# Groupnorm and self-attention: every second head with its queries on the partitions

**Profiler page.** One profiled execution on the slowest core, in us unless ns is written; L12 is line 12 of the kernel. 1 busy time (PEld: TensorE's weight loads), 2 busy tenths in 40 slices (PEclk: granted clock), 3 DMA queues, 4 the chain that ended last, 5 costly groups with the idle time before them and its releaser, 6 DMA issues.

```text
span 3621.5 us, 102219 instructions
## 1 busy us (share of the span) xinstructions
PE 3501.7 (97%) x41808; PEld 2165.2 (60%) x41808; DVE 2590.2 (72%) x4436; ACT 2758.5 (76%) x4933; POOL 2469.8 (68%) x2108
## 2 busy tenths in 40 slices
PE   3899999999999999999999999999999999999998
PEld 2566666666666665665665666666665666666654
DVE  7777777777777777777777777677777777777664
ACT  4687877777777777777777777777877778777774
POOL 4577767666666776766766766676766766766765
PEclk7999999999999999999999999999999999999999
DMA  3122223323223222323223222222222222222221
GB/s 107 44 56 60 79 52 79 72 53 89 60 66 77 70 61 70 81 52 82 68 59 85 55 74 72 67 70 64 80 60 74 69 66 79 58 60 61 57 61 54
DMA packets 294356, 244.71 MB, mean 68 GB/s; under 512 B 169216, under 2 KB 267520, under 8 KB 293888
## 3 DMA queue, kind: packets, MB, share of 16 engines
q1 hardware_dynamic: 293888, 238.17, 25.7%
HBM read 69.74 MB, written 33.55 MB: 29 GB/s over the span
## 4 chain that ended last, share of the span: by engine, by line
PE 87%; DVE 9%; POOL 2%; DMA 1%; SPq 1%; issue 1%; ACT 0%; POOLq 0%; DVEq 0%; ACTq 0%
PE G L396 17%; PE M L434 12%; PE S L454 11%; PE S L455 11%; PE G L488 8%; PE G L424 8%; PE O L473 6%; PE O L477 6%; PE O L475 6%; DVE mx L857 3%; DVE mxp L865 1%; POOL plo L1176 1%; PE O L440 1%; DVE bnst L768 1%; DVE vb L843 0%
## 5 line engine op out<-in xcount | busy, mean ns | idle before, releaser
L1176 POOL TENSOR_TENSOR plo<-p,phi 128x512 f16<-128x512 f32 x2048 | 2411.5, 1185 | 1052.5 <-ACT p L730 1032.3
L857 DVE TENSOR_REDUCE mx<-M 128x1 f32<-128x512 f32 x2048 | 1392.4, 688 | 885.5 <-PE M L434 874.0
L730 ACT ACTIVATE phi<-S 128x512 f16<-128x512 f32 x2048 | 1224.7, 598 | 725.3 <-PE S L455 687.0
L730 ACT ACTIVATE p<-S 128x512 f32<-128x512 f32 x2048 | 1220.0, 596 | 0.0
L473 PE MATMUL O<-vb,phi 128*128 128x65 f16 x8192 | 953.4, 194 | 5.0 <-POOL plo L1176 3.7
L475 PE MATMUL O<-vb,phi 128*128 128x64 f16 x8192 | 954.4, 193 | 0.0
L477 PE MATMUL O<-vb,plo 128*128 128x65 f16 x8192 | 947.4, 193 | 0.0
L473 PEld LDWEIGHTS O<-vb,phi 128*128 128x128 f16 x8192 | 766.1, 97 | 261.1 <-POOL plo L1176 16.5
L475 PEld LDWEIGHTS O<-vb,phi 128*128 128x128 f16 x8192 | 757.1, 98 | 236.8 <-issue 0.3
L396 PE MATMUL G<-xh,wT 128*128 128x512 f16 x3072 | 792.4, 380 | 5.4 <-DVE xh L829 5.4
L434 PE MATMUL M<-qk 128*128 128x512 f16 x2048 | 779.9, 381 | 13.5 <-DVE mx L857 4.7
(11 more groups left out here) (102 smaller groups left out, 2017.0 us busy)
## 6 DMA issues: line engine op xcount, KB each, us to landing
qk<-qkhi SPq DMA_DIRECT2D x1024, 64.0 KB, 2.0
xin<-in_x_dram SPq DMA_DIRECT2D x64, 512.0 KB, 3.5
qk<-qklo SPq DMA_DIRECT2D x512, 64.0 KB, 2.0
yb<-in_x_dram SPq DMA_DIRECT2D x60, 512.0 KB, 4.3
out_dram<-yb SPq DMA_DIRECT2D x60, 512.0 KB, 2.9
qk<-mxs SPq DMA_DIRECT2D x256, 2.0 KB
oT<-in_L_conv_w_qkv_dram SPq DMA_DIRECT2D x12, 256.0 KB, 4.9
oT<-onh SPq DMA_TRANSPOSE x128, 3.2
```

The lines of the kernel that those rows point to most:

```text
L730: e = nc.scalar.activation(dst[:, s % RING, :], S[s % 2][:, :], ACT.Exp, bias=math.log(P_UNIT), scale=float(D) ** -0.5 / QK_UNIT ** 2)
L857: nc.vector.reduce_max(mx2[:, i % NT, i // NT:i // NT + 1], M[i % 2][:, :], AX.X).then_inc(reduced, 1)
L1176: nc.gpsimd.tensor_tensor(plo[:, s % RING, :], p32[:, s % RING, :], phi[:, s % RING, :], ALU.subtract).then_inc(plo_done, 1)
```

**Starting point.**

- time, median of 3: 3620.77 us
- profiled execution: time, span: 3623.29 us, 3621.5 us
- granted TensorE clock, mean: 0.991 of full speed
- busy share: PE, ACT, DVE, POOL: 97%, 76%, 72%, 68%
- mean busy share of the 16 DMA engines: main queue: 25.7%
- pairs of heads, steps: 64, 2048

**Task.**

```python
# x (16, 512, 32, 32) float32; 32 groups, 8 heads of d = 64, n = 1024 positions
x_norm = group_norm32(x, gamma, beta)                      # eps 1e-6
qkv = jnp.einsum('oc,bchw->bohw', w_qkv, x_norm) + b_qkv[None, :, None, None]
q, k, v = jnp.split(qkv, 3, axis=1)                        # each (b, 8, 64, 1024)
attn = jnp.einsum('bhdn,bhdm->bhnm', q, k) * d ** (-0.5)
attn = jax.nn.softmax(attn, axis=-1)
out = jnp.einsum('bhnm,bhdm->bhdn', attn, v).reshape(b, c, h, w)
return x + jnp.einsum('oc,bchw->bohw', w_proj, out) + b_proj[None, :, None, None]
```

**Change tried.** A pair has now 16 steps in place of 32. One head of a pair (KH) goes as before, with one bank S and one bank M in place of two each, and rings of two in place of four. The other head (QH) is taken in 8 units of 128 queries, one in two steps: its scores are made with the queries on the partitions, 1024 keys wide, into one two-bank tile F; VectorE reduces that tile to its negated maximum and scales it to a bias; ScalarE takes both exponentials from F with that bias; GpSimd subtracts; and two DMA transposes (float16 high and low part, 128x1024 each) turn the probabilities for the multiplication with the values, which follows two units later. `max_tile`, the transposed maxima and their placing remain for the KH head only. Keys are placed by DMA in one piece of 1024, and the steps of the laid-in work are numbered anew.

```diff
-        RING = 4
-        p32 = sb("p32", [P, RING, BANK], F32)
-        phi = sb("phi", [P, RING, BANK], F16)
-        plo = sb("plo", [P, RING, BANK], F16)
...
+        p32 = sb("p32", [P, 2, BANK], F32)
+        phi = sb("phi", [P, 2, BANK], F16)
+        plo = sb("plo", [P, 2, BANK], F16)
+        f32 = sb("f32", [P, N], F32)
+        fhi = sb("fhi", [P, 2, N], F16)
+        flo = sb("flo", [P, 2, N], F16)
+        fhiT = sb("fhiT", [P, 2, NT, P], F16)
+        floT = sb("floT", [P, 2, NT, P], F16)
+        fmx = sb("fmx", [P, 2], F32)
+        fbias = sb("fbias", [P, 2], F32)
...
-        S = [bank("S0"), bank("S1")]
-        M = [bank("M0"), bank("M1")]
...
+        S, M = bank("S"), bank("M")
+        F = ctx.enter_context(nc.psum_tensor("F", [P, N], F32))
...
+        LAG = 2
...
+        MAX_TILES = {t: (2 * (t - 7), 2 * (t - 7) + 1) for t in range(7, 15)}
+        MX_CAST_AT, MX_TR_AT, MX_COPY_AT = 15, 15, 0
...
+            def turn_hi(n):
+                wait(sp, f_hi, n + 1)
+                wait(sp, f_pv, n - 1)
+                sp.dma_start_transpose(fhiT[:, n % 2, :, :], fhi[:, n % 2, :]).then_inc(hi_turned[n % 2], 16)
+            def turn_lo(n):
+                wait(sp, f_lo, n + 1)
+                wait(sp, f_pv, n - 1)
+                sp.dma_start_transpose(floT[:, n % 2, :, :], flo[:, n % 2, :]).then_inc(lo_turned[n % 2], 16)
...
+            def max_tile(pair, i, bank, buffers=1):
+                t, half = tile_of(i)
+                wait(pe, reduced, STEPS * pair + i + 1 - buffers)
+                nc.tensor.matmul(bank[:, :], qk[:, pair % 2, KH, Q1, t * P:(t + 1) * P],
+                                 qk[:, pair % 2, KH, K1, half * BANK:(half + 1) * BANK],
                                  start=True, stop=True).then_inc(max_mm, 1)
...
+            def scores(s):
+                g, u = s // STEPS, s % STEPS
+                half, mt = u // NT, u % NT
+                wait(pe, exp_done, s)
                 if u == 0:
-                    wait(pe, mx_ready, at(MX_PLACED * HEADS, MX_PLACED * (head + 1)))
-                    if hd == 0:
-                        for group in (1, 2):
-                            wait(pe, lo_placed[group], at(LO_PLACED * PAIRS, LO_PLACED * (head // 2 + 1)))
+                    wait(pe, mx_ready, MX_PLACED * (g + 1))
                 q, k = slice(half * BANK, (half + 1) * BANK), slice(mt * P, (mt + 1) * P)
-                nc.tensor.matmul(S[s % 2][:, :], qk[:, par, hd, K1, k], qk[:, par, hd, Q1, q], start=True, stop=False)
-                nc.tensor.matmul(S[s % 2][:, :], qk[:, par, hd, K2, k], qk[:, par, hd, Q2, q],
+                nc.tensor.matmul(S[:, :], qk[:, g % 2, KH, K1, k], qk[:, g % 2, KH, Q1, q], start=True, stop=False)
+                nc.tensor.matmul(S[:, :], qk[:, g % 2, KH, K2, k], qk[:, g % 2, KH, Q2, q],
                                  start=False, stop=True).then_inc(scores_mm, 1)
-            def values(at, s):
-                head, u = s // HSTEPS, s % HSTEPS
-                par, hd, half, mt = head // 2 % 2, head % 2, u // NT, u % NT
+            def unit_scores(n):
+                g, m = n // UNITS, n % UNITS
+                wait(pe, f_exp, n)
+                if m == 0:
+                    wait(pe, k_hi, HI_PLACED * (g + 1))
+                    wait(pe, k_lo, LO_PLACED * (g + 1))
+                if m % 4 == 0:
+                    wait(pe, q_hi[m // 4], HI_PLACED * (g + 1))
+                    wait(pe, q_lo[m // 4], LO_PLACED * (g + 1))
+                for q, k in ((Q1, K1), (Q2, K2)):
+                    for half in range(HALVES):
+                        cols = slice(half * BANK, (half + 1) * BANK)
+                        mm = nc.tensor.matmul(F[:, cols], qk[:, g % 2, QH, q, m * P:(m + 1) * P],
+                                              qk[:, g % 2, QH, k, cols], start=(q == Q1), stop=(q == Q2))
+                mm.then_inc(f_mm, 1)
...
+            def weigh(o, hi, lo, v, start, stop):
+                nc.tensor.matmul(o, hi, v[:, 0:D + 1], start=start, stop=False, skip_group_check=True)
+                nc.tensor.matmul(o[:, 0:D], hi, v[:, VLO:VW], start=False, stop=False, skip_group_check=True)
+                return nc.tensor.matmul(o, lo, v[:, 0:D + 1], start=False, stop=stop, skip_group_check=True)
...
+            def unit_values(n):
+                g, m = n // UNITS, n % UNITS
+                j = m % 4
+                if j == 0:
+                    wait(pe, o_evac[QH], 2 * g + m // 4)
+                    wait(pe, v_ready, 2 * g + 2)
+                wait(pe, hi_turned[n % 2], 16 * (n // 2 + 1))
+                wait(pe, lo_turned[n % 2], 16 * (n // 2 + 1))
+                for mt in range(NT):
+                    mm = weigh(O[QH][:, j * (D + 1):(j + 1) * (D + 1)], fhiT[:, n % 2, mt, :], floT[:, n % 2, mt, :],
+                               vb[:, g % 2, mt, QH, :], j == 0 and mt == 0, mt == NT - 1)
+                mm.then_inc(f_pv, 1)
...
+            for g, b, p, t, s, n in steps():
+                has_next, next_but_one = g + 1 < ALL_PAIRS, g + 2 < ALL_PAIRS
+                if t % 2 == 0 and in_units(n):
+                    unit_scores(n)
+                if in_steps(s - 2):
+                    values(s - 2)
+                if in_steps(s):
+                    scores(s)
+                if t % 2 == 0 and in_units(n - 2):
+                    unit_values(n - 2)
+                tiles = MAX_TILES.get(t, ()) if has_next else ()
...
+            def exponentials(s):
+                wait(act, scores_mm, s + 1)
+                wait(act, pv_mm, s - 1)
+                for dst in (phi, p32):
+                    e = nc.scalar.activation(dst[:, s % 2, :], S[:, :], ACT.Exp, bias=math.log(P_UNIT), scale=SCALE)
+                e.then_inc(exp_done, 1)
+            def unit_exponentials(n):
+                shift = fbias[:, n % 2:n % 2 + 1]
+                wait(act, f_shift, n + 1)
+                wait(act, f_lo, n - 1)
+                wait(act, hi_turned[n % 2], 16 * (n // 2))
+                nc.scalar.activation(fhi[:, n % 2, :], F[:, :], ACT.Exp, bias=shift, scale=SCALE).then_inc(f_hi, 1)
+                wait(act, f_lo, n)
+                nc.scalar.activation(f32[:, :], F[:, :], ACT.Exp, bias=shift, scale=SCALE).then_inc(f_exp, 1)
...
+            def unit_maxima(n):
+                wait(dve, f_mm, n + 1)
+                nc.vector.tensor_reduce(fmx[:, n % 2:n % 2 + 1], F[:, :], AX.X, ALU.max, negate=True).then_inc(f_max, 1)
+                wait(dve, f_max, n + 1)
+                nc.vector.tensor_scalar(fbias[:, n % 2:n % 2 + 1], fmx[:, n % 2:n % 2 + 1], SCALE, math.log(P_UNIT),
+                                        ALU.mult, ALU.add).then_inc(f_shift, 1)
...
+                if in_steps(s):
+                    wait(pool, exp_done, s + 1)
+                    nc.gpsimd.tensor_tensor(plo[:, s % 2, :], p32[:, s % 2, :], phi[:, s % 2, :],
+                                            ALU.subtract).then_inc(plo_done, 1)
+                if t % 2 == 0 and in_units(n):
+                    wait(pool, f_exp, n + 1)
+                    wait(pool, lo_turned[n % 2], 16 * (n // 2))
+                    nc.gpsimd.tensor_tensor(flo[:, n % 2, :], f32[:, :], fhi[:, n % 2, :],
+                                            ALU.subtract).then_inc(f_lo, 1)
```

More of the change, by code:

```diff
@@ L49, in groupnorm_attention @@
     PAIRS = HEADS // 2
-    HSTEPS = HALVES * NT
-    PSTEPS = 2 * HSTEPS
-    STEPS = HEADS * HSTEPS
+    KH, QH = range(2)
+    STEPS, UNITS = HALVES * NT, NT
+    ALL_PAIRS = BATCH * PAIRS
+    SCALE = float(D) ** -0.5 / QK_UNIT ** 2
     WT = 4 * CT
@@ L162, in groupnorm_attention @@
             sem(n) for n in ("qk_mm", "qk_evac", "qk_hi", "qk_lo"))
-        hi_placed = [sem(f"hi_placed{i}") for i in range(4)]
-        lo_placed = [sem(f"lo_placed{i}") for i in range(4)]
+        k_hi, k_lo = sem("k_hi"), sem("k_lo")
+        q_hi = [sem("q_hi0"), sem("q_hi1")]
+        q_lo = [sem("q_lo0"), sem("q_lo1")]
         HI_PLACED, LO_PLACED = 4 * 16, 2 * 16
@@ L192, in wait @@
         def wait(eng, semaphore, count):
-            if isinstance(count, int) and count <= 0:
+            if count <= 0:
                 return
             eng.wait_ge(semaphore, count)
[L205 to L216, removed]
@@ L231, in groupnorm_attention @@
[L231 to L243, removed]
@@ L248, in behind, with slot_of, xs_of, bank_of @@
+        LAST_RES_AT = ((3, 1), (3, 3), (3, 5), (3, 7))
+        def is_key(group):
+            return group < HALVES
+        def slot_of(group):
+            return group % (HALVES + 1)
+        def xs_of(b, t):
+            return yb if b == 0 and t % 2 else xs
+        def bank_of(group):
+            return G[1 - group % 2]
         def behind(pos, steps):
@@ new lines, in place_keys_hi, with place_keys_lo @@
+            def place_keys_hi(pair):
+                wait(sp, qk_hi, 4 * pair + 2)
+                for hd in range(2):
```

(228 more changed lines are left out.)

564 lines of the change are left out of this document (212 added, 352 removed).

**Forecast.** TensorE was taken to bound the kernel in its steady state: 3621 us less 217 for the removed matmuls plus 60 for stalls gives 3464, say 3465 us, range 3405 to 3640.

**Effect.** New time over old: 1.0457, so slower.

The changed kernel takes 3788.23 us (median of 4 runs, 3783.66 to 3790.75) against 3621.64 us: ratio 1.0457, 95% interval 1.0439 to 1.0476. It is 4.6% slower. The predicted time was 3465 us, so 323 us are to be explained, which is 5.05 us for each of the 64 pairs.

What follows compares the result with a forecast made beforehand.

Steps and rivals of the forecast that it cites:

- The maximum matmuls of every second head go, 217 us of TensorE, and the floor is about 3400 us: On TensorE: 1024 of 2048 max_tile matmuls go, 217 us; all others keep number and width, leaving about 3400 us.
- VectorE's work is nearly kept, and the other engines fit into 6.6 us a unit: In each two-step unit: one 1024-wide reduction replaces two of 512; other engines must fit into 6.6 us, where 7.1 stood.
- The duration forecast for the new reduction: On VectorE: a 1024-wide reduction should cost about 1.2 us, by 688 ns for 512.
- Each instruction lasts as long as in the kernel before: Unstated: durations were taken from the kernel before, such as GpSimd's 1.2 us for 512 columns.
- Single banks S and M cost short stalls, 60 us for all: In steps with two maximum tiles: single banks S and M add short stalls, 60 us for all of these.
- The clock: The prediction has no term for a change of clock.
- The closed loop through the score tile F takes 5.2 us and fits: In a unit: matmuls 0.9, maximum and bias 1.5, exponentials 2.1, queueing up to 0.6; about 5.2 us with hand-overs, within 6.6.
- The transposes fill about 70% of the queue, and their slack of 4 us mostly holds: DMA: sixteen transposes a pair, 22 us, fill the queue some 70%; low parts have about 4 us slack, sometimes eaten.
- The strongest way to the other side: DMA queue becomes the bound: transposes nearer 2.5 us, 58 us a pair, about 3720 us; any slowdown over 0.2% had 0.23.

**Why the prediction was wrong.**

The main cause of the measured outcome: **VectorE's float16 splits and casts of tensors in SBUF stand still while a GpSimd instruction is in flight, and the change puts those waits on TensorE's path.** With GpSimd's subtractions cut to 64 columns and everything else kept, the changed kernel took 3476.7 us in place of 3788.2, 312 us less. The same cut gave the kernel before only 50 us (from 3622.9 measured beside it to 3572.9). So about 260 us of the change's cost is this exposure, against a loss of 167 us overall.

Point by point:

- *The maximum matmuls of every second head go, 217 us of TensorE, and the floor is about 3400 us.* The count was right (1024 in place of 2048). With GpSimd short in both kernels, the change makes the kernel 96 us faster (3572.9 to 3476.7), so the gain exists, less than half of it after the stalls of the new order.
- *VectorE's work is nearly kept, and the other engines fit into 6.6 us a unit.* This step failed. The duration forecast for the new reduction held (1.22 us for 1024 columns). But VectorE's work was taken as a mean over the pair of heads. Of the 16 maximum reductions of the head that goes as before, 15 start in the second half of a pair (its last 8 of 16 steps), and there VectorE is busy 85% of the time, against 57% in the first half. A second half takes 32.2 us in the mean and a first half 24.8, where the forecast gives 26.4 for each (6.6 us a unit, which spreads the kernel's start and end over the units): the first came out shorter, and the whole excess is in the second. With GpSimd short a second half took 27.6 us and a first half 24.4.
- *Each instruction lasts as long as in the kernel before.* The prediction took this without saying so, and it failed where VectorE stands behind GpSimd. The float16 split of the outputs went from 860 to 1777 ns, and the two casts of the maxima from 368 and 190 to 1130 and 1369 ns, though their sizes did not change. With GpSimd short they took 736, 171 and 208. The new GpSimd instruction lasts 2.14 us where the old one lasted 1.19; made in two halves, with the same result and 105 us more of GpSimd's time, the kernel took 3694.0 us, 94 less.
- *Single banks S and M cost short stalls, 60 us for all.* Mis-sized. TensorE waited 164 us for VectorE at M and 104 us for the casts of the maxima, where the kernel before had 5 and 24. The casts are followed at once by TensorE's transposition, and it stood for them 63 times, 1.6 us each. With one bank, each refill of M also waits for whatever VectorE has in front of the reduction. Cutting only the reduction of M to 64 columns gave 3568.2 us, 220 less, and brought these waits to 70 and 44 us. This and the GpSimd cut overlap: both free VectorE in the same half, and their sum would be more than the miss of 323 us.
- *The clock* was not in the sum, and so was taken to stay. The mean granted clock fell from 0.991 to 0.973. Behind one standstill of TensorE at the casts, in which it was busy 2.32 of 4.30 us, the next 7.6 us had a mean of 0.78 of 2.4 GHz, so a part of them was at the level of 1.2 GHz. Behind the like standstill one pair later (busy 3.06 of 5.00 us) it stayed at 1.00, so not every one brings it down. With GpSimd short the mean was 0.991 again. By these means 1.8% of 3788 us, some 68 us, is an estimate of this part, inside the 312.
- *The closed loop through the score tile F takes 5.2 us and fits.* TensorE waited only 4.3 us in the whole run for the exponentials of F.
- *The transposes fill about 70% of the queue, and their slack of 4 us mostly holds.* The slack is right: 3.1 and 3.3 us to landing, 32 us of waits. The 69% measured is in part luck. A transpose was forecast to fill the 16 engines for 1.4 us; the queue's share before and after (25.7% of 3621.5 us, 69.0% of 3788.6) puts it at about 1.6 us, an estimate, and the kernel's longer time hid that. In the run with GpSimd short, near the forecast time, the share was 76.5%.
- *The strongest way to the other side was a full DMA queue, at 3720 us.* Its direction came true and its reason did not. With transposes of an eighth the size the queue fell to 29% and the time was 3780.6 us. (Its own terms, 16 transposes of 2.5 us on top of 26% of 57, add up to 55 us a pair and not to 58.) The slack is real but small: moving the outputs' split and its two transposes three steps earlier raised the wait for the turned low parts from 32 to 156 us and the time to 3837.9 us.

The 3476.7 us with GpSimd short lie 12 us from the forecast of 3465, but not by its terms: there the change gained 96 us and not 157 (217 less 60), and 50 us more came off waits that the kernel before had already.

The Trainium skill has the mechanism: "SBUF — State Buffer", section "SBUF: two separate sides", says that VectorE and GpSimd take a pair of SBUF ports in turn, each for a whole instruction, where VectorE runs in a two-port mode or has two inputs in SBUF. The trace agrees for both kinds: the cast with one input (1130 to 171 ns) and the subtractions with two (1777 to 736 ns), and no lengthening of what reads PSUM (688 ns throughout). The trace of the kernel before let one ask the question: the 512-column subtraction of the outputs took 684 to 1552 ns there, and a spread of twice the shortest on equal sizes can be a sign of such a wait.

What stays open: how the 94 us gained by the two halves divide between the casts and the outputs' split (TensorE's waits fell from 104 to 62 us at the casts and from 164 to 124 at M), and how much a second bank M alone would give. No run has one; the changed kernel already holds eight banks of PSUM.

**What to carry to other kernels.**

Check the busy time of an engine in the stretch where the work will stand, not over the whole span: 72% was 57% and 85% here. When an instruction of GpSimd is made longer, price the wait of every VectorE cast, scaling or two-tensor operation that reads only SBUF at up to its whole length, and look at which of them TensorE waits for at once; a double buffer hides such waits, and giving one away exposes them. Before moving such work elsewhere, see what its DMAs will stand in front of in the issuing queue.

**What the runs showed of the hardware that was not expected.**

- VectorE instructions of 8 elements lasted up to 2.1 us. All 107 casts of the changed kernel that took over 230 ns ended within 0.03 us of the end of a GpSimd instruction. With instructions back to back on GpSimd, two such casts in a row each waited for one of them.
- The bias of one element a partition (a tensor_scalar, 154 ns in the changed kernel and in that with GpSimd short) showed no wait, though it too reads only SBUF and a GpSimd instruction was in flight at the start of about 160 of the 512. The statistics of the group norm (679 ns) and the reduction of 16 elements (154 ns), both from SBUF, showed none either. No run here says why.
- Cutting 1024 DMA transposes from 256 KB to 32 KB shortened the low parts' median landing only from 3.3 to 2.3 us, with their issue at 1.13 us in place of 1.26.
